# A slot's own two turns stand together behind 9 to 14 filling steps, and the old slot's turns follow the scores at once in ten slots

**Trace summary.** How to read it: one execution, slowest core, us unless ns; L and a number is a source line. 1 busy time by engine, 2 the same in 40 slices (tenths; PEclk the granted TensorE clock), 3 DMA queues, 4 the chain that set the end, 5 groups by cost and what they waited for, 6 DMA issues and landing times.

```text
span 261.7 us, 5396 instructions; the slowest of 8 cores (258.7 to 261.7 us)
## 1 busy us (share of the span) xinstructions
PE 239.0 (91%) x2008; PEld 192.6 (74%) x2008; DVE 177.0 (68%) x393; ACT 159.0 (61%) x348; POOL 126.1 (48%) x185
## 2 busy tenths in 40 slices
PE   0099998999999999999999999989699999999995
PEld 0087885778777767766677777768698998879795
DVE  1679708768877987689977798926594957642422
ACT  2273557678768767698676787866464445661420
POOL 1099699955158233354965721874842250070000
PEclk9999999999999999999999999999999999999999
DMA  5973898092610400104604040013076444000002
GB/s 72 341 270 103 263 270 249 18 321 38 193 40 3 163 1 3 41 3 149 122 12 163 4 162 3 0 23 141 13 250 220 164 160 160 1 3 0 0 3 80
DMA packets 6074, 27.63 MB, mean 106 GB/s; under 512 B 800, under 2 KB 1056, under 8 KB 3360
## 3 DMA queue, kind: packets, MB, share of 16 engines
q1 hardware_dynamic: 6048, 27.28, 33.7%
HBM read 26.76 MB, written 0.52 MB: 104 GB/s over the span
## 4 chain that ended last, share of the span: by engine, by line
PE 60%; POOL 11%; DVE 9%; DMA 7%; issue 7%; ACT 5%; SPq 0%; DVEq 0%; ACTq 0%; POOLq 0%
PE ps L1026 10%; PE ps L1008 10%; PE ps L1232 8%; POOL w L278 8%; PE ps L1243 8%; PE ps L1138 7%; DMA staged<-in_weights 4%; PE ps L1124 4%; PE ps L1162 3%; DMA xr<-in_x 3%; PE ps L1287 2%; PE ps L1298 2%; PE ps L1269 2%; ACT tile L521 2%; DVE ps L757 1%
## 5 line engine op out<-in xcount | busy, mean ns | idle before, releaser
L278 POOL TENSOR_TENSOR w<-staged,w 128x256 fp32r<-128x256 f32 x108 | 84.2, 809 | 46.2 <-ACT w L466 32.5
L521 ACT ACTIVATE tile<-tile,least 128x512 f32<-128x512 f32 x64 | 45.9, 719 | 7.2 <-DVE least L768 6.9
L531 ACT ACTIVATE pT<-ps 128x512 f32<-128x512 f32 x64 | 36.3, 593 | 22.7 <-PE ps L1138 22.5
L757 DVE SCALAR_TENSOR_TENSOR ps<-ps,mask 128x512 f32<-128x512 f32 x64 | 42.8, 691 | 3.3 <-PE ps L1124 3.2
L768 DVE CUSTOM_DVE_ANT_0 tile<-ps,away 128x512 f32<-128x512 f32 x64 | 42.5, 682 | 1.0 <-ACT away L512 1.0
L1138 PE MATMUL ps<-ident,tile 128*128 128x128 f32 x256 | 36.5, 275 | 1.9 <-ACT tile L521 1.6
L1138 PEld LDWEIGHTS ps<-ident,tile 128*128 128x128 f32 x256 | 29.3, 140 | 11.3 <-ACT tile L521 6.5
L466 ACT ACTIVATE w<-staged 128x512 fp32r<-128x512 f32 x52 | 28.5, 619 | 6.6 <-DMA staged<-in_weights 4.0
L1008 PE MATMUL ps<-enc,w 128*128 128x512 f32 x96 | 29.2, 419 | 0.0
L1026 PE MATMUL ps<-w,enc 128*128 128x512 f32 x96 | 28.8, 415 | 0.0
L1232 PEld LDWEIGHTS ps<-xT,w 128*128 128x128 f32 x192 | 24.9, 191 | 3.7 <-issue 1.8
(11 more groups left out here) (101 smaller groups left out, 350.7 us busy)
## 6 DMA issues: line engine op xcount, KB each, us to landing
staged<-in_weights SPq DMA_DIRECT2D x20, 1024.0 KB, 6.1
staged<-in_enc SPq DMA_DIRECT2D x1, 1024.0 KB, 6.9
bias_out<-in_rows SPq DMA_DIRECT2D x3, 256.0 KB, 5.7
xr<-in_x SPq DMA_DIRECT2D x2, 256.0 KB, 5.4
xh<-in_x SPq DMA_DIRECT2D x2, 256.0 KB, 7.5
bias_v<-in_rows SPq DMA_DIRECT2D x2, 256.0 KB, 9.8
mask<-in_mask_self SPq DMA_DIRECT2D x1, 512.0 KB, 7.8
norm_s<-in_rows SPq DMA_DIRECT2D x2, 256.0 KB, 7.5
```

The lines of the kernel that those rows point to most:

```text
L278: last = pool.tensor_tensor(block_part(n, LO)[:, c, first:first + PIECE], staged[:, n % STAGES, c, first:first + PIECE], block_part(n, HI) ...
L521: act.activation(tile[:, u % TILES], tile[:, u % TILES], ACT.Exp, scale=-1.0, bias=least[:, u % TILES:u % TILES + 1], accum_out=rowsum[:, ...
L531: act.activation(pT[:, u % P_HEADS], turn_bank(u).rearrange("p (k q) -> p k q", k=KT), ACT.Copy)\
L757: dve.scalar_tensor_tensor(score_bank(u), score_bank(u), -float(HD) ** -0.5, mask[:, t], ALU.mult, ALU.mult).then_inc(masked, 1)
```

**Timings so far.**

- median of 3 runs: 263.69 us (263.04 to 263.79)
- the profiled execution, its own time: 263.5 us
- its span, slowest core: 261.7 us (cores 258.7 to 261.7)
- TensorE (PE) busy: 239.0 us, 91% of the span
- VectorE (DVE) busy: 177.0 us, 68%
- ScalarE (ACT) busy: 159.0 us, 61%
- GpSimd (POOL) busy: 126.1 us, 48%
- granted TensorE clock: 0.998 of full speed or more on each core

**Task.**

```python
ln_out = layernorm(hidden_states, ln1_s, ln1_b)
q, k, v = jnp.split(ln_out @ w_qkv + b_qkv, 3, axis=-1)
ctx = merge_heads(attention(split_heads(q), split_heads(k), split_heads(v), ltor_mask))
x = hidden_states + ctx @ w_ao + b_ao
q = layernorm(x, ln2_s, ln2_b) @ w_q + b_q
k, v = jnp.split(encoder_states @ w_kv + b_kv, 2, axis=-1)
ctx = merge_heads(attention(split_heads(q), split_heads(k), split_heads(v), cross_mask))
x = x + ctx @ w_co + b_co
x = x + gelu(layernorm(x, ln3_s, ln3_b) @ w1 + b1) @ w2 + b2
# then a single-head attention over the encoder states, with alpha * delta added to x

def attention(q, k, v, mask):          # 16 heads of 32 features
    scores = jnp.einsum('bhqd,bhkd->bhqk', q, k) / jnp.sqrt(jnp.float32(HD))
    scores = scores * mask - 10000.0 * (1.0 - mask)
    return jnp.einsum('bhqk,bhkd->bhqd', softmax(scores), v)
```

**Patch.** Only the table of counts changes. The sum of each entry is unchanged, and so are the order of the filling steps and the orders of all other engines. In the ten entries with index 1 to 5, 7, 8 and 11 to 13 the first count goes from 1 to 0 (entry 0 has no old turns and began with 0). In the eleven entries with index 0 to 5, 8, 9 and 12 to 14 the third count becomes 0, and nearly all that it held goes before the slot's first turn. Entries 6 and 10 are the same as before.

```diff
-GAPS = [(0, 12, 5, 7), (1, 9, 4, 4), (1, 9, 4, 4), (1, 9, 4, 4), (1, 8, 3, 3), (1, 9, 4, 3), (1, 8, 5, 3), (1, 9, 3, 4),
-        (1, 7, 2, 1), (1, 9, 4, 3), (1, 8, 4, 3), (1, 8, 3, 4), (1, 8, 4, 3), (1, 7, 3, 2), (1, 6, 3, 1)]
+GAPS = [(0, 16, 0, 8), (0, 14, 0, 4), (0, 14, 0, 4), (0, 14, 0, 4), (0, 12, 0, 3), (0, 14, 0, 3), (1, 8, 5, 3), (0, 10, 3, 4),
+        (0, 10, 0, 1), (1, 13, 0, 3), (1, 8, 4, 3), (0, 9, 3, 4), (0, 13, 0, 3), (0, 11, 0, 2), (1, 9, 0, 1)]
```

**Effect.** Change in run time: +0.30%.

The kernel with the change took 264.00 us (median of 20 runs, 263.64 to 265.01) against 263.13 us for the kernel before, run beside it (median of 20 runs; one of them stood out far from the rest and is left out of the comparison). The ratio is 1.0030, 95% interval 1.0019 to 1.0042: slower by 0.8 us. The profiled execution took 263.80 us, with a span of 262.0 us on its slowest core, core 5. (In slot 0 the joined turns stand behind 16 filling steps, outside the 9 to 14 of the title.)

What follows compares the result with a forecast made beforehand. The prediction took TensorE to bound the kernel where the change acts: 263.7 - 0.5 + 0.6 = 263.8 us, put at 263.6 us since some of the 2.1 us of waits may go; range 261.9 to 265.2 us.

Steps and rivals of the forecast that it cites:

- the wrong sign: Likeliest case 263.6 us; chances: faster by over 0.3% 0.32, within 0.3% 0.40, slower 0.28.
- waits of 2.1 us: TensorE's waits over the fifteen slots: 1.3 us for an exponential, 0.5 us and 0.3 us; some may go.
- the switches: TensorE changing between kinds of work in the slots; nearly free except at the lone step after the scores.
- The lone filling step's extra 0.20 us: Between scores and old turns: the step takes 0.43 us, 0.20 us over its share, which stays with the scores' end.
- 0.05 us is gained in each of ten slots: Behind the scores, where the lone position goes: 10 x 0.05 = 0.5 us gained.
- Splitting a slot's own turns cost nothing, so joining them gives nothing: At each slot's own two turns: no gain from putting them together.
- ScalarE comes about 0.2 us later: Second copy of a slot's joined turns: 0.60 - 0.45, with the latency about 0.2 us, later; slack in slots 1 to 4.
- The 0.6 us that it charged to slots 5, 9 and 14: ScalarE's later second copy in the slots that feed a norm: 3 x 0.2 = 0.6 us lost.
- The strongest way to slower: Behind the scores: late copies and exponentials make the old turns wait 0.2 us in ten slots, giving 265.6 us.

Runs made afterwards that it cites:

- the last two runs: Against the kernel before: the whole change with entry 3's own turns apart, 268.96 us; the same with entry 9 apart and scales copied earlier in five steps, 267.55 us.
- the kernel with all three causes taken away: The whole change, but scales copied earlier in five steps and own turns of entries 3 and 9 apart, against the kernel before: 267.55 us, ratio 0.9990.

**Why the prediction was wrong.**

The forecast was 263.6 us, a hair faster, most likely within 0.3%; the change made the kernel slower by 0.30% (0.19 to 0.42%), 264.00 us against 263.13 us. The measured time lies inside the stated range of 261.9 to 265.2 us, but the forecast had the wrong sign. That the two times are only 0.4 us apart is in part luck: the forecast counted from 263.69 us, the median of three runs, and the 20 runs gave 263.13 us.

**The main cause of the slowdown** is new waiting of TensorE in six of the fifteen steps of the loop (from the scores of one slot to those of the next), 1.55 us by the length of the steps, against 0.45 us gained in others. It has two parts, and each was taken away by itself:

1. *The old slot's turns wait for VectorE to scale the contexts of the slot before.* They write the PSUM bank that holds those contexts. TensorE's list of waits has 1.5 us for it in five places (steps 2, 3, 4, 11, 13), where the kernel before had none. It takes both halves of the change in steps 2 and 4: with the turns at once but a slot's own turns apart, they took 8.20 and 7.55 us instead of 8.46 and 7.77 us; with the own turns joined but one filling step ahead of the old ones they took 8.24 and 7.56 us. In step 11 the turns at once are enough (8.72 us against 8.49 us), and in step 13 joining alone brings 0.08 of the 0.13 us. When ScalarE copied the scales ahead of its last exponential in five steps, with nothing else of the change altered, the slots became 0.85 us shorter, and the kernel was at 1.0009 of the one before (0.9999 to 1.0019). Steps 2, 4, 11 and 13, where this is the only new wait, make up 0.76 of the 1.55 us.
2. *A filling step that is not ready yet is reached before a slot's first turn instead of behind it.* TensorE works its list off in order, so it stands still and has the turn of 0.44 us still to do. In step 9 that is a wait of 0.43 us for GpSimd's weights; with this one entry put back step 9 went from 8.89 to 8.44 us and no other step moved. In step 3 it is a PSUM bank that VectorE empties 4.85 us after the scores, before and after the change; TensorE now comes to it with both turns still to do. These two steps make up the other 0.79 us. In step 3 the wait on the scaling runs beside this one: with this entry alone put back the step took 8.49 us instead of 8.61 us, with the scales alone copied earlier 8.59 us, and with both done 8.20 us.

With both taken away, steps 1 to 14 were 1.71 us shorter than with the change and 0.47 us shorter than before.

Point by point:

- *TensorE bounds the slots, and the work in each stays the same; only waits of 2.1 us and the switches can be saved.* Right that its work did not change. The 2.1 us are the three largest waits; a fourth of 0.2 us is not in the sum. But 1.0 us of the 2.1 us was a wait that only one core had, in a step 0 of 8.77 us where the others took 7.64 us, so there was less to save; the wait for exponentials on core 5 even grew, from 0.2 to 0.5 us, though the step with the new part (step 8) kept its 7.07 us. And but for the wait for exponentials, the prediction did not ask which waits of the kernel before had length zero only because something stood in front of them.
- *The lone filling step's extra 0.20 us belongs to the end of the scores and stays; 0.05 us is gained in each of ten slots.* Right in kind, too large in sum. Behind the scores, eight transposes took 1.02 us where behind the lone step they had taken 0.87 us, so 0.15 of the 0.20 us stayed. With this half of the change alone four of the ten steps were 0.06 to 0.07 us shorter, five others 0 to 0.03 us, and one lost 0.23 us to the scaling: the slots became 0.07 us shorter instead of 0.5 us, and the time did not move (ratio 1.0004). The Trainium skill, TensorEngine Tiling (Array Packing), Key Properties, says that changing the tiling mode drains TensorE. The scores use tiles of 32 rows, and what comes behind them uses all 128, before and after; the trace agrees as far as it goes, with 0.15 to 0.20 us at this place in either kernel, but no run here tells this cause from another.
- *Splitting a slot's own turns cost nothing, so joining them gives nothing.* This step failed. Joining alone made the kernel slower, 263.78 us against 262.95 us (ratio 1.0037, 1.0023 to 1.0051): 0.17 us gained in step 0, 0.34, 0.42 and 0.08 us lost in steps 3, 9 and 13. In steps 3 and 9 the turn between filling steps was not a cost but a cover: it ran while the next step's bank or weights were made ready.
- *ScalarE comes about 0.2 us later, which matters in slots 5, 9 and 14 and not in 1 to 4.* This step failed in both halves. The 0.6 us that it charged to slots 5, 9 and 14 did not come: steps 5 and 14 became 0.08 and 0.05 us shorter, step 6 stayed, and step 9's loss was a wait for GpSimd, whose work came no later in the loop. Elsewhere the delay was larger, since ScalarE's key rounding stands between the two copies: on core 5 the copy of the scales began 0.48 us after the scores of slot 2 instead of 0.14 us. And it did reach the path in slots 1 to 3, through a wait in `turn` for the scaled contexts that the prediction never looked at. There, exponentials had slack, as the prediction said; the scaling behind them had none.
- *The strongest way to slower: the old turns wait behind the scores 0.2 us in ten slots.* The place was right. The releaser was the scaling and not the exponential, and it was 0.3 us in five steps.

**What to carry to other kernels.**

When an instruction of the engine that sets the time is moved earlier, list every semaphore that it waits for and read the slack of each from the timeline, the ones with a free PSUM bank too; the list of waits shows only those that are already too late. Small pieces of ready work in between others on an in-order engine may be what hides the next piece's wait, so that joining them moves a wait from behind work to in front of it. And where the total moves by a third of a per cent, the length of each step of the loop, read on all cores, tells causes apart that the total can't.

**What the runs showed of the hardware.**

- The steps of the loop are far steadier than the total. Steps 6, 7, 8 and 10, which nothing moved, had medians within 0.03 us in eight kernels on two chips, while the 20 runs of one kernel spread over 1.4 us (263.64 to 265.01 us).
- On the chip of the last two runs the kernel before took 268.02 us instead of 262.95 us, and the records show a mean granted clock of 0.96 to 0.99 on all cores, where the other chip had 0.998 or more. On core 5 of the kernel with all three causes taken away it was 0.94 from 40 to 60 us, 1.00 from 60 to 166 us and 0.96 from 200 us on. Of the loop only step 0 showed it in the medians (8.29 us instead of 7.50 us); the steps behind it were as long as on the other chip.
- With the whole change the loop had little play at this place: ScalarE's copy of the scales moved ahead of one exponential (0.34 us earlier against the scores of slot 2 on core 5) shortened four steps by 0.13 to 0.28 us each.
